# Attention and mixture-of-experts layer in fp32: other order of loads, weight splits and rotations in the first four slots

## Chip, cores and metric

One core of a Trainium2 chip runs the whole program in one launch. The metric is the device time of a run in microseconds (us); lower is better. Engine names in the profile: PE is TensorE (PEld its weight loads), DVE is VectorE, ACT is ScalarE, POOL is GpSimd, SP is SyncE; SPq is SyncE's queue, from which nearly every transfer is issued.

## What is computed

`x` is 64 x 128 x 512, `ctx_512` is 64 x 128 x 128, all float32. Cut to what matters:

```python
hidden = layernorm(x)                                    # per row of 512
q_hk  = (hidden @ Wq.T).reshape(B, S, 16, 128)           # 16 heads
q_big = rope(einsum('bshk,hkq->bshq', q_hk, w_kc_q))     # 384 wide
kv_r  = rope(ctx_512)
q_r   = einsum('bshq,hqr->bhsr', q_big, W_qr)            # 64 wide
k_r   = einsum('bld,hdr->bhlr', kv_r, W_kr)
attn  = softmax(einsum('bhsr,bhlr->bhsl', q_r, k_r))
ctx   = einsum('bhsd,hkd->bhsk', einsum('bhsl,bld->bhsd', attn, kv_r), w_kc_kv)
x = x + ctx.reshape(B, S, 2048) @ Wo.T
x = x + moe(layernorm(x))        # 8 experts of width 128, top 2, bf16 weights
```

## The kernel before

The 64 sequences are worked on in 16 groups of 4 (512 columns to a matmul), the 16 heads in 8 pairs. One pair of one group is a **slot**; slot n has group `t.g = n // 8` and pair `t.p = n % 8`, and there are 128 attention slots. The work of a slot is pipelined over the slots behind it: queries (`query`) and their expansion (`expand`) in slot n, keys (`keys`) and reduced queries (`reduced_queries`) in slot n + 1, scores, softmax, transposes and context in slot n + 2, the output product in slot n + 3. The mixture of experts runs behind and after that. Below, query(2, 1) is side 1 (the second head) of the query product in slot 2, and so on.

Each fp32 product is made of three passes (`three_passes`, L1268 to L1270): every operand is split into a rounded part (`_hi`) and the rest (`_lo`). ScalarE makes the rounded copies, GpSimd or VectorE subtract for the rest. Group 0 also splits the weights: for pairs 0 to 7 the raw `wq` and `kcq` tiles are loaded (`load_wq` L333, `load_kcq` L345), rounded on ScalarE (`split_hi`, L735), subtracted on GpSimd (`split_lo`, L648, counted by `w_lo_done`), and stored split to DRAM (`store_wq` L351, `store_kcq` L355), from where later groups read both parts. A ring slot is loaded anew only when its store has landed. In the same slots `v_product` (L1291) makes the product of `kc_kv` and `wo` of each pair; its raw operands are `kc_kv_raw` and `wo_raw` (`load_v_raw`, L360, L361), and its result is split by `v_hi` (L743) and `v_lo` (L1102).

Nothing plans this at run time. Each engine has its own `slot(t)` function, a list of steps written out by hand, and takes them strictly in order; semaphores hold a step until what it reads is there. So one step that waits holds everything behind it on its engine, and on SyncE it holds the issue of every later transfer. The steps that the change touches:

- SyncE, prologue: identity, the 4 tiles of the first rows `xn`, weights, tables, `first_kv`. Slot 0 ends with `load_x_rows(1, 0)` (L403), slot 1 has `load_turned(1)` (L410, `x_turned`, 1024 KB), `load_kv(1)` (L393), and at its end the rest of `qr_w` (L536, 1344 KB) and the first `acc` (L379, 2 x 512 KB).
- SyncE, each of the first slots: `store_wq(pair + 1, 0)`, which waits for GpSimd's subtraction, stands ahead of `load_kcq(t, 0)`, which waits only for the expansion.
- VectorE: `row_stats` of group 1 (L950) reads `x_rows` and stands ahead of `rest_of_q(t, 0)` (L1107), the step that gives `q_lo`. `kvt_lo` (L1221) of group 0 stands ahead of `rope_last` and `rope_halves` (L1163, L1164) in slot 0.
- GpSimd: `rotate_context(0)` (L636 to L642) is in the prologue, ahead of slot 0. `add_turned` (L653, counted by `rot_sum`) finishes the rotation of queries.
- ScalarE: `exponentials` (L832), `take_q` (L827), `split_hi` and `take_k_r` (L845) share the engine in a fixed order. In a slot it is take_q(n, 0), split_hi(kcq side 1), exponentials 0, take_q(n, 1), split_hi(wq side 0 of the next pair), exponentials 1, `v_hi`, take_k_r.
- TensorE: query(0, 0) waits for all of `xt_hi` and all of `xt_lo`; `v_product(t, 1)` of slots 0 and 1 stands last in its slot.

```python
for j in range(QT):                       # expand, TensorE
    at_least(pe, rope_done, QT * (2 * t.n + side - 1) + max(j + 1, 2))
# reduced_queries, TensorE, slot 2
pe.wait_ge(qr_rest_loaded, 16)
pe.wait_ge(k_r_ready, t.n)
pe.wait_ge(rot_sum, 2 * QT * t.n)
```

Of the kernel before, what the change touches and what calls it, by code (L numbers as in the profile page):

```python
# [39 lines left out]
GB = 4  # L40
# [32 lines left out]
def layer_block(nc, x, x_turned, ctx_rows, ctx_turned, wq, kcq, qr, kr, kc_kv, wo, rope_q, rope_kv, rope_kv_t, ident_in, router_in, w13, w2, before_in,  # L73
                wq_split, kcq_split, v_split, attended, w13_b, w2_b, turned_rows, weight_rows, scale_rows, out):
    stack = ExitStack()
    with stack:
# [246 lines left out]
        def _(sp):  # L323
# [76 lines left out]
            def load_x_rows(g, half):  # L400
                sp.wait_ge(stats_done, GB * g + 2 * half)
                rows = slice(2 * half, 2 * half + 2)
                sp.dma_start(x_rows[:], x_groups[g][:, rows]).then_inc(x_loaded, 16)  # L403
# [53 lines left out]
            def slot(t):  # L457
# [38 lines left out]
                if t.drains():  # L496
                    return
                if t.p in (0, 2) and t.has_next_group() and t.n > 0:
                    load_x_rows(t.g + 1, t.p // 2)
# [4 lines left out]
                if t.n == 0:  # L504
                    sp.dma_start(qr_w[:, 0:2], qr[:, 0:2]).then_inc(qr_loaded, 16)
                if t.p == 5 and t.has_next_group():
                    load_scales(t.g + 1)
                if t.splits(0):
                    store_kcq(t.p, 1)
                if t.splits(-1):  # L510
                    store_wq(t.pair(-1), 0)
                if ends_group:
                    store_acc(t, 0)
                load_kcq(t, 0)
                if t.splits(-1):
                    store_wq(t.pair(-1), 1)
                    store_kcq(t.pair(-1), 0)
                if ends_group and t.has_group():
                    refill_acc(t, 0)
                if t.p == 1 and t.has_next_group():  # L520
                    load_turned(t.g + 1)
                if t.p == 1 and t.has_next_group():
                    load_kv(t.g + 1)
# [8 lines left out]
                if t.n == 0:  # L532
                    load_x_rows(1, 0)
                    load_v_raw(1)
                if t.n == 1:
                    sp.dma_start(qr_w[:, 2:H], qr[:, 2:H]).then_inc(qr_rest_loaded, 16)  # L536
                    for half in range(2):
                        load_acc(0, half)
                if t.splits(2) and t.splits(1) and t.n >= 3:
# [4 lines left out]
            sp.dma_start(ident[:], ident_in).then_inc(ident_loaded, 16)  # L544
            for b in range(GB):
                sp.dma_start(xn[:, b], x_groups[0][:, b]).then_inc(first_x_loaded[b], 16)
# [8 lines left out]
            sp.dma_start(tab_kv[:], rope_kv).then_inc(consts_loaded, 16)  # L555
            sp.dma_start(first_kv[:, 0], kv_groups[0]).then_inc(kv_loaded, 16)
            for side in range(2):
# [8 lines left out]
        def _(pool):  # L566
# [100 lines left out]
            def slot(t):  # L667
# [15 lines left out]
                if t.splits(0) and t.n > 0:  # L683
                    split_lo(t.p, 3)
                if t.runs(2):
                    scale_probs(t, 0)
                    scale_probs(t, 1)
                if t.splits(-1):
                    split_lo(t.pair(-1), 0)
                if t.runs(0):  # L690
                    add_turned_whole(t.n, 0, t.p % 2)
                if t.p == 7 and t.has_next_group():
                    rest_of_x(t.g + 1, 2)
                    rest_of_x(t.g + 1, 3)
                if t.runs(0):
                    add_turned_halves(t.n, 0, t.p % 2)
                if t.splits(-1):
                    split_lo(t.pair(-1), 1)
                    split_lo(t.pair(-1), 2)
# [24 lines left out]
            nc.gpsimd.tensor_tensor(kr_lo[:], kr_raw[:], kr_hi[:].bitcast(fp32), ALU.subtract).then_inc(kr_lo_done, 1)  # L724
            pool.wait_ge(consts_loaded, 32)
            rotate_context(0)
            over_slots(pool, slot)

        @block.scalar
        def _(act):  # L730
# [127 lines left out]
            def slot(t):  # L858
# [53 lines left out]
                if not t.queries_first():  # L912
                    take_q_r(t)
                if t.splits(-1):
                    split_hi(t.pair(-1), 2)
                if n in (0, 1):
                    v_hi(t, 1)
# [6 lines left out]
                if n == STEPS + 1:  # L924
                    silu_of(3)

            for b in range(2):
                first_x_norm(b)
# [13 lines left out]
        def _(dve):  # L942
# [172 lines left out]
            def rest_of_ctx(t, half):  # L1115
# [4 lines left out]
                                        ALU.subtract).then_inc(ctx_lo_done, 1)  # L1120

            def add_out(t, b):
                if not t.runs(3):
                    return
                if t.p == 3 and b % 2 == 0:
                    dve.wait_ge(acc_loaded[b // 2], 16 * (t.g + 1))
                dve.wait_ge(out_done, GB * (t.n - 3) + b + 1)
                nc.vector.tensor_tensor(acc[:, b], out_bank(t.n, b)[:], acc[:, b], ALU.add).then_inc(acc_added, 1)  # L1128
# [37 lines left out]
            def slot(t):  # L1166
# [51 lines left out]
                add_out(t, 3)  # L1218
                if p == 0 and t.has_group():
                    dve.wait_ge(kvt_hi_done, t.g + 1)  # L1220
                    nc.vector.tensor_tensor(kvt_lo[:], kvt[:, 0].rearrange("p b l -> p (b l)"), kvt_hi[:].bitcast(fp32),  # L1221
                                            ALU.subtract).then_inc(kvt_lo_done, 1)
                if p == 2 and t.has_group():
# [12 lines left out]
                if t.value_pair() is not None:  # L1236
                    v_lo(t, 1)
                if t.runs(2):
                    rest_of_ctx(t, 0)
                    rest_of_ctx(t, 1)  # L1240
# [23 lines left out]
        def _(pe):  # L1264
# [28 lines left out]
            def query(t, side):  # L1293
                if not t.runs(0):
                    return
                if t.p == 0 and side == 0:
                    pe.wait_ge(xt_hi_done, GB * (t.g + 1))
                    if t.g == 0:
                        pe.wait_ge(xt_lo_done, GB)
                    else:  # L1300
                        pe.wait_ge(x_rest_done, KT * t.g)
                if t.splits(0):
                    pe.wait_ge(w_lo_done, 4 * t.p + side + 1)
                else:
                    pe.wait_ge(wq_loaded[side], 16 * (t.n + 1))
                if side == 0:
                    at_least(pe, q_r_ready, t.n - 1)
                elif t.n >= 3:
                    pe.wait_ge(q_lo_done, 2 * t.n + 1)
                else:  # L1310
                    at_least(pe, q_lo_done, 2 * t.n)
                tile = [slice(k * K, (k + 1) * K) for k in range(KT)]
                last = three_passes(query_bank(t, side)[:], [((wq_ring[:, side, 0, tile[k]], wq_ring[:, side, 1, tile[k]]),
                                               (xt_hi[:, t.g % 2, k].rearrange("p b s -> p (b s)"),
                                                xt_lo[:, t.g % 2, k].rearrange("p b s -> p (b s)"))) for k in range(KT)])
                last.then_inc(q_done, 1)

            def expand(t, side):
# [7 lines left out]
                for j in range(QT):  # L1326

                    at_least(pe, rope_done, QT * (2 * t.n + side - 1) + max(j + 1, 2))
# [194 lines left out]
            def slot(t):  # L1523
# [52 lines left out]
                expand(t, 1)  # L1576
                if n in (0, 1):
                    v_product(t, 1)
# [108 lines left out]
```

## Time and profile before

| | us |
|---|---|
| median of 3 runs | 3287.03 (3285.74 to 3287.69) |
| the profiled execution, its own time | 3288.68 |
| its span | 3286.9 |
| TensorE busy in the span | 3255.6 (99%) |
| mean granted TensorE clock | 0.997 of full speed |

The span runs from the first to the last instruction of the core; 1.8 us of the profiled execution lie around it. Matmuls overlap in the records, so that the step from one to the next is shorter than the duration shown.

### The profile page before, as it was taken

How to read it: one execution, taken by the hardware profiler on the slowest of the kernel's cores; microseconds unless marked ns; L12 is line 12 of the kernel's file. 1: busy time of each engine (PE TensorE's matmuls, PEld its weight loads, DVE VectorE, ACT ScalarE, POOL GpSimd, SP SyncE). 2: the span in 40 equal slices, each digit the busy share in tenths (PEclk: the TensorE clock that was granted, in tenths of full speed). 3: DMA queues.
4: the chain of work that ended last, by engine and by line, in shares of the span. 5: the costliest groups of instructions: out<-in, count | busy, mean ns of one | idle time of the engine just before them, and what ended most of it. 6: DMA issues, size and time to landing. Idle time of an engine off the chain costs nothing.

```text
span 3286.9 us, 47021 instructions
## 1 busy us (share of the span) xinstructions
PE 3255.6 (99%) x17050; PEld 2364.1 (72%) x17050; DVE 2488.6 (76%) x4460; ACT 1266.4 (39%) x3590; POOL 1846.5 (56%) x1548
## 2 busy tenths in 40 slices
PE   6999999999999999999999999999999999999999
PEld 4777777777777777777777777777777777774444
DVE  5777878787877878787878778787878787764443
ACT  3443433434343434334343434343343434342322
POOL 5765646474655556464746555564647465435444
PEclk8999999999999999999999999999999999999999
DMA  6556554545445454545454454545454544537664
GB/s 230 206 195 211 163 197 139 184 155 188 157 159 186 150 180 148 198 139 184 155 190 156 158 187 149 181 148 197 141 184 154 190 157 129 174 146 294 231 224 160
DMA packets 182407, 581.47 MB, mean 177 GB/s; under 512 B 18849, under 2 KB 33313, under 8 KB 161441
## 3 DMA queue, kind: packets, MB, share of 16 engines
q1 hardware_dynamic: 179872, 575.30, 51.1%
q0 software_dynamic: 2304, 3.15, 0.7%
q8 instruction: 138, 2.26, 0.3%
q14 instruction: 93, 0.75, 0.1%
HBM read 516.19 MB, written 68.48 MB: 178 GB/s over the span
## 4 chain that ended last, share of the span: by engine, by line
PE 96%; POOL 1%; DVE 1%; DMA 1%; issue 0%; ACT 0%; SPq 0%; POOLq 0%
PE ps_q L1361 11%; PE ps_q L1268 8%; PE ps_q L1269 8%; PE ps_q L1270 8%; PE ps_out L1268 7%; PE ps_out L1270 7%; PE ps_out L1269 7%; PE ps_big L1268 5%; PE ps_big L1269 5%; PE ps_big L1270 5%; PE ps_big L1506 5%; PE ps_s L1378 4%; PE ps_s L1385 3%; PE ps_s L1268 2%; PE ps_s L1520 2%; PE ps_s L1270 2%
## 5 line engine op out<-in xcount | busy, mean ns | idle before, releaser
L653 POOL TENSOR_TENSOR rot<-rot,turned 128x512 f32<-128x512 f32 x768 | 980.8, 1291 | 1131.3 <-DVE turned L1164 966.9
L1128 DVE TENSOR_TENSOR acc<-ps_out,acc 128x512 f32<-128x512 f32 x507 | 350.5, 691 | 154.8 <-PE ps_out L1270 142.0
L832 ACT ACTIVATE probs<-ps_s,neg_max 128x128 f32<-128x128 f32 x1024 | 361.5, 371 | 175.0 <-DVE neg_max L1132 175.0
L827 ACT ACTIVATE q_hi<-ps_q 128x512 fp32r<-128x512 f32 x253 | 151.6, 599 | 714.6 <-PE ps_q L1270 714.6
L1268 PE MATMUL ps_out<-v_ring,ctx_hi 128*128 128x512 f32 x1014 | 408.1, 402 | 0.4 <-DVE acc L1128 0.4
L1270 PE MATMUL ps_out<-v_ring,ctx_lo 128*128 128x512 f32 x1014 | 396.3, 391 | 0.0
L1268 PE MATMUL ps_q<-xt_hi,wq_ring 128*128 128x512 f32 x1012 | 395.0, 390 | 0.9 <-ACT xt_hi L747 0.9
L1269 PE MATMUL ps_out<-v_ring,ctx_hi 128*128 128x512 f32 x1014 | 395.8, 390 | 0.0
L1269 PE MATMUL ps_q<-xt_lo,wq_ring 128*128 128x512 f32 x1012 | 393.9, 389 | 0.0
L1270 PE MATMUL ps_q<-xt_hi,wq_ring 128*128 128x512 f32 x1012 | 393.8, 389 | 0.0
L1361 PE MATMUL ps_q<-rot,qr_w 128*64 128x512 f32 x1536 | 360.0, 604 | 11.2 <-issue 10.3
L1107 DVE TENSOR_TENSOR q_lo<-ps_q,q_hi 128x512 fp32r<-128x512 f32 x253 | 174.8, 691 | 237.7 <-ACT q_hi L827 237.7
L664 POOL TENSOR_TENSOR probs<-probs,inv_sum 128x512 f32<-128x512 f32 x256 | 266.5, 1041 | 87.3 <-DVE inv_sum L1137 87.0
L1268 PE MATMUL ps_big<-q_hi,kcq_ring 128*128 128x512 f32 x768 | 301.8, 393 | 9.1 <-DVE q_lo L1107 4.5
L1269 PE MATMUL ps_big<-q_lo,kcq_ring 128*128 128x512 f32 x768 | 301.0, 392 | 0.0
L1270 PE MATMUL ps_big<-q_hi,kcq_ring 128*128 128x512 f32 x768 | 299.5, 390 | 0.0
L1118 DVE TENSOR_TENSOR ctx_lo<-ps_s,ctx_hi 128x512 fp32r<-128x512 f32 x256 | 168.8, 688 | 143.0 <-ACT ctx_hi L855 139.6
L626 POOL TENSOR_TENSOR hidden<-gated,wide 128x512 bf16<-128x512 f32 x128 | 162.7, 1272 | 168.7 <-DVE gated L1086 165.0
L1361 PEld LDWEIGHTS ps_q<-rot,qr_w 128*64 128x64 f32 x1536 | 99.8, 137 | 184.1 <-issue 184.1
L1268 PEld LDWEIGHTS ps_out<-v_ring,ctx_hi 128*128 128x128 f32 x1014 | 190.5, 188 | 54.7 <-issue 11.7
L1268 PEld LDWEIGHTS ps_q<-xt_hi,wq_ring 128*128 128x128 f32 x1012 | 190.0, 188 | 41.8 <-ACT xt_hi L747 1.1
L1270 PEld LDWEIGHTS ps_out<-v_ring,ctx_lo 128*128 128x128 f32 x1014 | 190.3, 188 | 40.9
(175 smaller groups left out, 6614.3 us busy)
## 6 DMA issues: line engine op xcount, KB each, us to landing
wq_ring<-wq_split SPq DMA_DIRECT2D x240, 512.0 KB, 3.3
v_ring<-v_split SPq DMA_DIRECT2D x120, 1024.0 KB, 4.8
kcq_ring<-kcq_split SPq DMA_DIRECT2D x240, 384.0 KB, 3.0
wide<-weight_rows SPq DMA_DIRECT2D x16, 2048.0 KB, 9.0
acc<-x_dram SPq DMA_DIRECT2D x32, 512.0 KB, 4.0
attended<-acc SPq DMA_DIRECT2D x32, 512.0 KB, 5.1
y<-attended SPq DMA_DIRECT2D x16, 1024.0 KB, 6.2
kept<-attended SPq DMA_DIRECT2D x16, 1024.0 KB, 11.3
```

The costliest lines, as they stand in the source:

```text
L626: nc.gpsimd.tensor_tensor(hidden[g % 2][:, e].rearrange("p b s -> p (b s)"), gated[:, u % 2], wide[g % 2][:, e], ALU.mult).then_inc(hidden ...
L653: nc.gpsimd.tensor_tensor(rot[:, at, j], rot[:, at, j], turned[:, j], ALU.add).then_inc(rot_sum, 1)
L664: nc.gpsimd.tensor_tensor(probs[:, side], probs[:, side], inv_sum[:, side].unsqueeze(2).broadcast_to([P, GB, P]), ALU.mult).then_inc(probs ...
L832: last = nc.scalar.activation(probs[:, side, b], ps_s[side][:, b * P:(b + 1) * P], ACT.Exp, bias=neg_max[:, side, b:b + 1], accum_out=row_ ...
L1107: nc.vector.tensor_tensor(q_lo[:, side], query_bank(t, side)[:], q_hi[:, side].bitcast(fp32), ALU.subtract).then_inc(q_lo_done, 1)
L1118: nc.vector.tensor_tensor(ctx_lo[:, rows].rearrange("p b h s -> p (b h s)"), ps_s[half][:], ctx_hi[:, rows].rearrange("p b h s -> p (b h s ...
L1128: nc.vector.tensor_tensor(acc[:, b], out_bank(t.n, b)[:], acc[:, b], ALU.add).then_inc(acc_added, 1)
L1268: nc.tensor.matmul(out, w_hi, x_hi, start=i == 0, stop=False)
L1269: nc.tensor.matmul(out, w_hi, x_lo, start=False, stop=False)
L1270: last = nc.tensor.matmul(out, w_lo, x_hi, start=False, stop=i == len(pairs) - 1)
L1361: last = nc.tensor.matmul(ps_q[side * R:(side + 1) * R, :], qr_w[:, 2 * t.pair(1) + side, j], rot[:, at, j].rearrange("p b s -> p (b s)"), ...
L1506: last = nc.tensor.matmul(ps[u % 2][:], w13_e[:, e, which, k], rows_e[g % 2][:, k], start=k == 0, stop=k == KT - 1)
```

## The change

All edits lie ahead of slot 4:

1. The tiles 2 and 3 of the first rows are issued from ScalarE's queue, ahead of its first activation, instead of SyncE's.
2. query(0, 0) makes its 8 passes that need only `xt_hi` first, and waits for `xt_lo` behind them.
3. SyncE: `first_kv` moves from the prologue into slot 0, behind `load_kcq(0, 0)`. `load_x_rows(1, 0)` moves up within slot 0, behind the first `qr_w`. In slots 0 to 2 `load_kcq(t, 0)` no longer stands behind `store_wq(pair + 1, 0)`. The rest of `qr_w` moves from the end of slot 1 to the middle of slot 1, ahead of that slot's stores. The first `acc` loads and `load_x_rows(1, 1)` move to the middle of slot 2, `load_kv(1)` to the end of slot 2, `load_turned(1)` to the end of slot 3.
4. GpSimd: `rotate_context(0)` moves from the prologue into slot 1, behind split_lo(pair 1, kcq side 1); in slot 0 split_lo(pair 1, wq side 1) moves ahead of `add_turned_halves`.
5. VectorE: `kvt_lo` of group 0 moves to behind `rope_halves` and `v_lo(0, 1)`.
6. TensorE and ScalarE: `v_product(0, 1)` moves from the end of slot 0 to ahead of the third part of expand(0, 1), and its `v_hi` to ahead of the split of `kcq`.

```diff
 # SyncE, slot
-                if t.p in (0, 2) and t.has_next_group() and t.n > 0:
+                if t.p in (0, 2) and t.has_next_group() and t.n > 2:
                     load_x_rows(t.g + 1, t.p // 2)
...
                     sp.dma_start(qr_w[:, 0:2], qr[:, 0:2]).then_inc(qr_loaded, 16)
+                    load_x_rows(1, 0)
...
-                if t.splits(-1):
+                if t.splits(-1) and t.n > 2:
                     store_wq(t.pair(-1), 0)
...
                 load_kcq(t, 0)
+                if t.n == 0:
+                    sp.dma_start(first_kv[:, 0], kv_groups[0]).then_inc(kv_loaded, 16)
+                if t.n == 1:
+                    sp.dma_start(qr_w[:, 2:H], qr[:, 2:H]).then_inc(qr_rest_loaded, 16)
+                if t.n == 2:
+                    for half in range(2):
+                        load_acc(0, half)
+                    load_x_rows(1, 1)
+                if t.splits(-1) and t.n <= 2:
+                    store_wq(t.pair(-1), 0)
...
-                if t.p == 1 and t.has_next_group():
+                if t.p == 1 and t.has_next_group() and t.g > 0:
                     load_turned(t.g + 1)
-                if t.p == 1 and t.has_next_group():
                     load_kv(t.g + 1)
...
                 if t.n == 0:
-                    load_x_rows(1, 0)
                     load_v_raw(1)
-                if t.n == 1:
-                    sp.dma_start(qr_w[:, 2:H], qr[:, 2:H]).then_inc(qr_rest_loaded, 16)
-                    for half in range(2):
-                        load_acc(0, half)
+                if t.n == 2:
+                    load_kv(1)
+                if t.n == 3:
+                    load_turned(1)
 # GpSimd, slot
+                if t.n == 1:
+                    pool.wait_ge(consts_loaded, 32)
+                    rotate_context(0)
...
+                if t.n == 0:
+                    split_lo(t.pair(-1), 1)
...
+                if t.splits(-1) and t.n > 0:
+                    split_lo(t.pair(-1), 1)
                 if t.splits(-1):
-                    split_lo(t.pair(-1), 1)
                     split_lo(t.pair(-1), 2)
 # ScalarE, ahead of the first activation
+            for b in range(2, GB):
+                nc.scalar.dma_start(xn[:, b], x_groups[0][:, b]).then_inc(first_x_loaded[b], 16)
 # VectorE, slot
-                if p == 0 and t.has_group():
+                if p == 0 and t.has_group() and n > 0:
+                    rest_of_kvt(t)
...
+                if n == 0:
+                    rest_of_kvt(t)
 # TensorE, query and expand
+                if t.written_out and t.n == 0 and side == 0:
+                    out = query_bank(t, side)[:]
+                    for k in range(KT):
+                        columns = xt_hi[:, 0, k].rearrange("p b s -> p (b s)")
+                        nc.tensor.matmul(out, wq_ring[:, side, 0, tile[k]], columns, start=k == 0, stop=False)
+                        nc.tensor.matmul(out, wq_ring[:, side, 1, tile[k]], columns, start=False, stop=False)
+                    pe.wait_ge(xt_lo_done, GB)
...
+                    if t.written_out and t.n == 0 and side == 1 and j == 2:
+                        v_product(t, 1)
```

## Rows read from the trace of the kernel before

**Rows 1.** The page: busy time of the engines, shares of the last chain.
```profile
PE 3255.6 (99%) x17050; PEld 2364.1 (72%) x17050; DVE 2488.6 (76%) x4460; ACT 1266.4 (39%) x3590; POOL 1846.5 (56%) x1548
...
PE 96%; POOL 1%; DVE 1%; DMA 1%; issue 0%; ACT 0%; SPq 0%; POOLq 0%
```
**Rows 2.** Stretches: busy us (instructions) by engine, then PEclk, DMA share, GB/s.
```profile
0.00:105.00 105.00, 79.69 (x355) 56.95 (x356) 61.15 (x116) 37.10 (x87) 62.23 (x59) 0.92 0.61 217
105.00:3200.00 3095.00, 3093.25 (x16315) 2269.84 (x16314) 2392.03 (x4290) 1211.44 (x3473) 1746.12 (x1460) 1.00 0.52 176
...
65.00:68.00 3.00, 0.00 (x0) 0.00 (x0) 0.00 (x0) 0.00 (x0) 0.00 (x0) 0.70 1.06 387
...
108.00:111.00 3.00, 3.00 (x24) 2.34 (x25) 1.40 (x3) 0.60 (x1) 2.92 (x5) 1.00 1.12 419
```
**Rows 3.** Timeline of PE: start, duration, what; in brackets idle before it.
```profile
13.58 0.47 PE L1268 MATMUL ps_q<-xt_hi,wq_ring 128*128 128x512 f32 x1 [0.87 <-ACT xt_hi L747]
...
26.80 0.50 PE L1268 MATMUL ps_big<-q_hi,kcq_ring 128*128 128x512 f32 x1 [1.99 <-DVE turned L1164]
...
32.11 0.50 PE L1268 MATMUL ps_out<-xt_hi,wq_ring 128*128 128x512 f32 x1 [0.73 <-POOL wq_ring L648]
...
39.63 0.79 PE L1268 MATMUL ps_big<-q_hi,kcq_ring 128*128 128x512 f32 x1 [4.51 <-DVE q_lo L1107]
...
47.11 2.79 PE L1361 MATMUL ps_q<-rot,qr_w 128*64 128x512 f32 x12 [0.73 <-issue]
...
72.08 4.94 PE L1361 MATMUL ps_q<-rot,qr_w 128*64 128x512 f32 x12 [9.53 <-issue]
...
81.05 0.50 PE L1268 MATMUL ps_big<-q_hi,kcq_ring 128*128 128x512 f32 x1 [1.60 <-DVE turned L1164]
```
**Rows 4.** Chain that ended last, in order of time, 0 to 130 us.
```profile
2.13 4.68 DMA xn<-x_dram
...
33.92 4.34 DMA x_rows<-x_dram
...
40.42 0.43 PE ps_big L1269
...
54.90 9.30 DMA qr_w<-qr_dram
...
81.55 0.23 PE ps_big L1269
...
112.56 5.17 DMA wq_ring_raw<-wq_dram
```
**Rows 5.** Timeline of SyncE's queue: transfers issued.
```profile
57.48 2.73 SPq L333 DMA_DIRECT2D wq_ring_raw<-wq_dram  x2
```
**Rows 6.** Timeline of ScalarE in slot 2.
```profile
60.97 0.53 ACT L735 ACTIVATE kcq_ring<-kcq_ring_raw 128x384 fp32r<-128x384 f32 x1 [4.54 <-DMA kcq_ring_raw<-kcq_dram]
...
62.77 0.60 ACT L827 ACTIVATE q_hi<-ps_out 128x512 fp32r<-128x512 f32 x1
...
69.47 0.63 ACT L735 ACTIVATE wq_ring<-wq_ring_raw 128x512 fp32r<-128x512 f32 x1 [6.09 <-DMA wq_ring_raw<-wq_dram]
...
71.38 0.61 ACT L845 ACTIVATE k_r<-ps_q 128x512 f32<-128x512 f32 x1
```
**Rows 7.** Timeline of GpSimd in slot 0.
```profile
21.53 1.27 POOL L636 TENSOR_TENSOR kv_next<-first_kv,tab_kv 128x512 f32<-128x512 f32 x1
...
25.83 1.26 POOL L648 TENSOR_TENSOR wq_ring<-wq_ring_raw,wq_ring 128x512 fp32r<-128x512 f32 x1
27.05 3.77 POOL L653 TENSOR_TENSOR rot<-rot,turned 128x512 f32<-128x512 f32 x3
```
**Rows 8.** Transfers issued in 0 to 60 us: count, KB each, median us to landing.
```profile
kcq_ring_raw<-kcq_dram SPq DMA_DIRECT2D x6, 192.0 KB, 4.4
...
wo_raw<-wo_dram SPq DMA_DIRECT2D x2, 512.0 KB, 5.3
...
xn<-x_turned_dram SPq DMA_DIRECT2D x1, 1024.0 KB, 5.9
```

More of the change, by code:

```diff
@@ L544, in _ @@
             sp.dma_start(ident[:], ident_in).then_inc(ident_loaded, 16)
-            for b in range(GB):
+            for b in range(2):
                 sp.dma_start(xn[:, b], x_groups[0][:, b]).then_inc(first_x_loaded[b], 16)
@@ L555, in _ @@
             sp.dma_start(tab_kv[:], rope_kv).then_inc(consts_loaded, 16)
-            sp.dma_start(first_kv[:, 0], kv_groups[0]).then_inc(kv_loaded, 16)
             for side in range(2):
@@ L724, in _ @@
             nc.gpsimd.tensor_tensor(kr_lo[:], kr_raw[:], kr_hi[:].bitcast(fp32), ALU.subtract).then_inc(kr_lo_done, 1)
-            pool.wait_ge(consts_loaded, 32)
-            rotate_context(0)
             over_slots(pool, slot)
@@ L913, in slot @@
                     take_q_r(t)
+                if n == 0:
+                    v_hi(t, 1)
                 if t.splits(-1):
                     split_hi(t.pair(-1), 2)
-                if n in (0, 1):
+                if n == 1:
                     v_hi(t, 1)
@@ L1120, in rest_of_ctx, with rest_of_kvt @@
                                         ALU.subtract).then_inc(ctx_lo_done, 1)
+            def rest_of_kvt(t):
+                dve.wait_ge(kvt_hi_done, t.g + 1)
+                nc.vector.tensor_tensor(kvt_lo[:], kvt[:, 0].rearrange("p b l -> p (b l)"), kvt_hi[:].bitcast(fp32),
+                                        ALU.subtract).then_inc(kvt_lo_done, 1)
             def add_out(t, b):
@@ L1218, in slot @@
                 add_out(t, 3)
-                if p == 0 and t.has_group():
-                    dve.wait_ge(kvt_hi_done, t.g + 1)
-                    nc.vector.tensor_tensor(kvt_lo[:], kvt[:, 0].rearrange("p b l -> p (b l)"), kvt_hi[:].bitcast(fp32),
-                                            ALU.subtract).then_inc(kvt_lo_done, 1)
+                if p == 0 and t.has_group() and n > 0:
+                    rest_of_kvt(t)
                 if p == 2 and t.has_group():
@@ L1237, in slot @@
                     v_lo(t, 1)
+                if n == 0:
+                    rest_of_kvt(t)
                 if t.runs(2):
@@ L1297, in query @@
                     pe.wait_ge(xt_hi_done, GB * (t.g + 1))
-                    if t.g == 0:
-                        pe.wait_ge(xt_lo_done, GB)
-                    else:
+                    if t.g > 0:
                         pe.wait_ge(x_rest_done, KT * t.g)
@@ L1312, in query @@
                 tile = [slice(k * K, (k + 1) * K) for k in range(KT)]
+                if t.written_out and t.n == 0 and side == 0:
[5 more added lines that the diff above has]
+                    pe.wait_ge(xt_lo_done, GB)
+                    for k in range(KT):
+                        last = nc.tensor.matmul(out, wq_ring[:, side, 0, tile[k]], xt_lo[:, 0, k].rearrange("p b s -> p (b s)"),
+                                                start=False, stop=k == KT - 1)
+                    last.then_inc(q_done, 1)
+                    return
                 last = three_passes(query_bank(t, side)[:], [((wq_ring[:, side, 0, tile[k]], wq_ring[:, side, 1, tile[k]]),
@@ L1576, in slot @@
                 expand(t, 1)
-                if n in (0, 1):
+                if n == 1:
                     v_product(t, 1)
```

## The prediction, written before the changed kernel ran

> **What bounds the kernel now.** I read the page first. TensorE is busy for 99% of the span, and 96% of the chain that ended last is TensorE's [rows 1]. So only TensorE's idle time, or its slow clock, can be won or lost. The table of stretches says where that idle time lies. From 105 to 3200 us TensorE idles 3095.0 - 3093.3 = 1.8 us at a full clock. From 0 to 105 us it idles 105.0 - 79.7 = 25.3 us at a mean clock of 0.92 [rows 2]. This is just the stretch that the change touches. A microsecond won there should reach the end, as no other engine has a deadline behind it.
>
> The timeline of TensorE gives the waits one by one [rows 3]: 0.87 us ahead of the first query, 1.99 in expand(0, 1), 0.73 ahead of query(1, 1), 4.51 ahead of expand(1, 0), 0.73 and then 9.53 ahead of the two first reduced_queries, 1.60 in expand(2, 1). Two of them also cost clock. Behind the wait of 4.51 us a matmul steps at 0.43 us, where it steps at 0.23 elsewhere [rows 4]. That is the lower of the two levels, 1.2 GHz against 2.4. Behind the 9.53 us the twelve matmuls of reduced_queries take 4.94 us where they took 2.79 before [rows 3]; in 65 to 68 us TensorE did nothing and the clock fell to a mean of 0.70 [rows 2]. Waits of 2 us and less show no such fall.
>
> What the two long waits wait for is seen on the queues.
> - 4.51 us: released by q_lo on VectorE [rows 3]. VectorE was held ahead of it by the statistics of x_rows, whose transfer was issued only at 33.92 and landed 4.34 us later [rows 4].
> - 9.53 us: the chain puts 9.30 us on the 1344 KB of qr_w, issued at 54.90, landed at 64.2 [rows 4]. But TensorE started only at 72.08. The last condition was k_r, copied at 71.38 to 71.99 on ScalarE, and ScalarE had stood 6.09 us for a raw wq tile [rows 6]. That tile was issued from 57.48 on [rows 5], behind x_turned, kv, qr_w, acc and x_rows. Together these are 1024 + 256 + 1344 + 1024 + 512 = 4160 KB, which at the 387 GB/s of 65 to 68 us [rows 2] is 11 us. The queue of transfers is the cause.
>
> **The change, step by step.** I place TensorE's work anew, with the durations of the rows.
>
> *Start.* query(0, 0) no longer waits for xt_lo ahead of its first pass; the eight passes without it take 8 x 0.23 = 1.8 us and cover VectorE's last subtractions. At most the 0.87 us is won; a row tile that lands late bounds it from below (next paragraph). I take -0.8.
>
> *First rows from ScalarE's queue.* The third tile was issued at 2.13 and landed 4.68 us later [rows 4], which is much for 256 KB: it shared the DMA engines with the weights issued behind it. Issued 1 to 2 us earlier it frees VectorE earlier, but the chain through GpSimd's power stays, so a gain is at most some 0.2 us. A loss: two tiles more share the engines with tile 1, and 512 KB at 387 GB/s are 1.35 us. I take 0, and keep -0.2 and +1.35 as bounds. The Trainium skill ("DMA: Bandwidth & Descriptors", Issuing engines are not separate DMA queues) says that transfers of all issuing engines interleave on the same 16 DMA engines and a second issuer saves only issue time; by that rule alone this edit would be worth nothing or the loss, and the sum would be up to 1.35 us higher.
>
> *Slot 0.* kvt_lo leaves the way of rope_halves, and v_product(0, 1) goes into the gap ahead of the third part of expand(0, 1). Of the 1.99 us about 0.3 stays: -1.7. kvt_lo is needed only by keys(1), over 8 us later.
>
> *query(1, 1).* It waited 0.73 us for GpSimd, which did rotate_context from 21.53 to 25.83 [rows 7]. Without that (4.3 us) and with the split ahead of the last rotation, the subtraction is done about 2 us ahead of its use: -0.7. The 4.3 us go to slot 1. There GpSimd waits for rope_halves anyway, and then has rotation and split_lo(2, 0) done at about 40.6, while I place query(2, 0) at 43.6. If that cover of 3 us were gone, up to 1.3 us would come back.
>
> *expand(1, 0).* x_rows is now issued at about 19.3 instead of 33.92. Even the longest bound, 8 us, has it there before VectorE comes to it at about 29.5. q_lo is then ready before query(1, 1) ends: -4.5. The clock doesn't fall, so that the work up to the next wait at 46.4 loses its excess. It took 39.63 to 46.38 = 6.75 us; at 0.23 us a pass and with the two-pass v_product it would be 4.0: -2.8.
>
> *A new wait: v_product(1, 0).* TensorE comes to it at about 33.6, 10 us earlier than before, and needs wo_raw. SyncE issues that behind store_kcq(1, 0), which waits for GpSimd: from 21.5 on a split (1.26), two rotations (2.5), a split, a rotation, a kcq split (1.0), to 28.7 [rows 7]; then four issues, to 30.0. At 5.3 us to landing [rows 8] it is there at 35.3: a wait of 1.7 us, and v_hi and k_r behind it on ScalarE leave another 0.7. Instead of 0.73 I have 2.4: +1.7. Bounds: 0.5 (transfers land in 4 us) and 3.
>
> *reduced_queries(2).* qr_w's rest is issued at about 36 and needs 9.3 us: there by 45.4, needed at 53. The wait becomes one of ScalarE's row of steps. load_kcq(1, 1) is issued behind store_kcq(2, 0) at about 47.1 and lands after 4.4 us [rows 8], at 51.5, or after some 3.5, now that little is queued. From its split to the end of the next q_hi ScalarE takes 60.97 to 63.37 = 2.4 us, and from split_hi(3, 0) to the end of k_r 69.47 to 71.99 = 2.5 us [rows 6]. So k_r is ready at 50.7 + 4.9 = 55.6 to 56.4. TensorE is free at about 53.2. The wait is some 2.8 us (2.4 to 3.2) instead of 9.53: -6.7. The wait of 4.51 us cost clock and those up to 2 us did not; 2.8 is nearer to the latter, so I take the full clock: -2.1, with 0 as the other bound.
>
> *expand(2, 1).* Same order, the wait stays at 1.6 to 2.0: +0.3.
>
> *Slots 3 and 4.* load_kv(1), 256 KB, comes behind the kcq load: +0.2. load_turned(1), 1024 KB, is now issued at the end of slot 3, ahead of kc_kv, wo, kvt and the wq tile of 112.56, and there the DMA engines are already full: 419 GB/s in 108 to 111 us [rows 2]. The chain that ended last runs through just this wq tile, 5.17 us to landing [rows 4]; ScalarE has its split ahead of exponentials 1. Nothing hides it. 1.05 MB at 387 GB/s is +2.7. Bounds: 0 (the queue drains first) and 2.7 for each of two waits.
>
> Sum: -0.8 - 1.7 - 0.7 - 4.5 - 2.8 + 1.7 - 6.7 - 2.1 + 0.3 + 0.2 + 2.7 = -14.4 us. Against the profiled execution's own time, 3288.7, that is 3274.3. That execution lies 1.7 us above the median of the runs, 3287.0, so I forecast 3272.6.
>
> **The rivals.** Below 6.6 us (0.2%) either way a measurement of this kernel doesn't tell a change from none.
> - *The moved 1 MB is hidden in slots 3 and 4.* For it: x_turned landed in 5.9 us even in the full queue [rows 8]. Against it: the chain through the wq tile. -14.4 - 2.7, and with the shorter bounds of the new waits -17 to -20: 3267 to 3270. Chance 0.18.
> - *The first rows come later* by 1.35 instead of the 0.8 won, the rule of the page above: 3274.7. Against it: the issue of both pairs runs in parallel, and the third tile's 4.68 us end earlier. 0.07.
> - *Slot 2's wait stays long.* If qr_w's 1344 KB, which now stand ahead of three stores and two weight tiles, delay kcq and wq tiles by 3.5 us, the wait is 6.3 and the clock falls: 3.5 + 2.1 = 5.6 less: 3278. For it: the same transfers made 12 us of queue before. Against it: over 10 us lie between them now. 0.13.
> - *Given back.* The backlog isn't removed but moved: if the 1280 KB delay slots 4, 5 and 6 by 2.7 us each (+5.4 more) and one fall of the clock (+2.8) comes with it, the gain is 14.4 - 8.2 = 6: 3281, no difference. 0.07.
> - *Slower.* One mechanism: the queue never drains before slot 10, because each of slots 4 to 9 splits and stores weights. Each slot's wq tile is then late by the 1280 KB, 3.4 us, and a 3.4 us wait seven times (slots 3 to 9) is 24 us against 17.3 won (the sum without slots 3 and 4): +6.5 or more with a fall of the clock, 3294. It decides from 5 slots on. Against it: the mean DMA share from 105 us on is 0.52 [rows 2]. 0.05.
>
> **How the numbers follow.** Forecast (3270 to 3275.5): 0.50. The time predicted is its middle, 3272.6. The range of 3266.5 to 3280 holds it, the hidden case, the late first rows and the long wait, 0.88 in all, and no bound of a single cost leaves it. Faster 0.88, same 0.07, slower 0.05.
>
> **What would show it.** In the profile after: the waits of 4.51 and 9.53 us gone, and the clock at full speed from 14 us on; a wait of 1 to 3 us at v_product(1, 0), released by wo_raw; 2.4 to 3.2 us ahead of reduced_queries(2), with k_r last; the third part of expand(2, 1) at about 62.5 us instead of 81.05; and 2 to 3 us of idle in slot 4, with ScalarE held by the wq tile. The prediction is wrong if the clock still falls before 80 us, if slots 4 to 9 show new waits of ScalarE for raw weight tiles, or if the first query starts later than 13.58.

## The result: 11.4 us faster, and the profile after

| | before | changed |
|---|---|---|
| median of 7 runs, us | 3285.96 (3284.77 to 3287.69) | 3274.55 (3273.14 to 3277.93) |
| span of the profiled execution | 3286.9 | 3272.9 |
| its own time | 3288.68 | 3274.82 |

The ratio is 0.9967 with a 95% interval of 0.9955 to 0.9978: 7 to 15 us faster. The forecast was 3272.6 in a range of 3266.5 to 3280, with 14.4 us won. Of the 3.0 us between the two gains, 1.1 come from before itself: its median of 7 runs is 3285.96, that of the first 3, from which the forecast was taken, 3287.03. Between the two profiled executions the gain is 3288.68 - 3274.82 = 13.9 us.

The stretches of the changed kernel answer to [rows 2]: from 0 to 105 us TensorE now idles 11.6 us instead of 25.3, but from 105 to 3200 it idles 4.4 instead of 1.8. So the change wins in the first slots and gives a little back behind 105 us. The three last rows are two stretches with a slow clock, the second in slot 4.

```profile
0.00:105.00 105.00, 93.38 (x441) 68.89 (x441) 71.92 (x132) 42.19 (x106) 74.98 (x70) 0.98 0.74 257
105.00:3200.00 3095.00, 3090.61 (x16288) 2262.08 (x16288) 2387.31 (x4287) 1207.80 (x3461) 1738.87 (x1453) 1.00 0.52 175
...
36.00:39.00 3.00, 2.17 (x4) 1.13 (x5) 1.91 (x4) 0.98 (x2) 2.92 (x5) 0.68 1.10 375
...
108.00:111.00 3.00, 2.45 (x4) 0.62 (x6) 2.97 (x6) 0.53 (x1) 2.32 (x2) 0.63 0.71 246
111.00:114.00 3.00, 3.00 (x13) 0.72 (x9) 1.98 (x3) 0.07 (x1) 1.62 (x2) 0.80 0.00 0
```

The timeline of TensorE in the changed kernel, with the same columns as [rows 3]:

```profile
3.92 4.53 PE L1296 MATMUL ps_big<-ident 128*128 128x128 f32 x20 [3.92 <-DMA ident<-ident_dram]
9.76 1.12 PE L1304 MATMUL ps_rows<-ident,xn 128*128 128x128 f32 x4 [1.31 <-ACT xn L776]
...
14.18 0.50 PE L1336 MATMUL ps_q<-xt_hi,wq_ring 128*128 128x512 f32 x1
...
36.83 1.79 PE L1312 MATMUL ps_rows<-wo_raw,kc_kv_raw 128*128 128x512 f32 x2 [1.88 <-DMA wo_raw<-wo_dram]
...
40.63 2.80 PE L1393 MATMUL ps_q<-rot,qr_w 128*64 128x512 f32 x12 [0.73 <-issue]
...
56.81 2.79 PE L1393 MATMUL ps_q<-rot,qr_w 128*64 128x512 f32 x12 [0.73 <-issue]
...
63.62 0.50 PE L1289 MATMUL ps_big<-q_hi,kcq_ring 128*128 128x512 f32 x1 [1.60 <-DVE turned L1185]
...
106.70 0.66 PE L1417 MATMUL ps_s<-ident,probs 128*128 128x128 f32 x4 [1.60 <-POOL probs L672]
108.55 1.89 PE L1312 MATMUL ps_rows<-wo_raw,kc_kv_raw 128*128 128x512 f32 x2 [1.19 <-DVE v_ring L1118]
...
110.36 3.68 PE L1393 MATMUL ps_q<-rot,qr_w 128*64 128x512 f32 x12
113.97 0.38 PE L1289 MATMUL ps_s<-pt_hi,kv_hi 128*128 128x256 f32 x1
```

The same place in slot 4 before, without a wait ahead of it:

```profile
124.07 2.79 PE L1361 MATMUL ps_q<-rot,qr_w 128*64 128x512 f32 x12
126.80 0.39 PE L1268 MATMUL ps_s<-pt_hi,kv_hi 128*128 128x256 f32 x1
```

Read as landmarks against [rows 3], this is a balance of the change:

| landmark | before | after | gain so far |
|---|---|---|---|
| first query | 13.58 | 14.18 | -0.6 |
| reduced_queries(1) | 47.11 | 40.63 | 6.5 |
| reduced_queries(2) | 72.08 | 56.81 | 15.3 |
| third part of expand(2, 1) | 81.05 | 63.62 | 17.4 |
| context product of slot 4 | 126.80 | 113.97 | 12.8 |
| last group of matmuls | 3280.82 | 3267.85 | 13.0 |

The waits of 4.51 and 9.53 us are gone. Behind slot 4 the gain hardly moves any more (12.8 to 13.0), as TensorE alone bounds the rest. The span lost 14.0 us; a further 1 us lies behind the last matmul.

The chain that ended last in the changed kernel names two transfers that [rows 4] did not, and the wq tile again:

```profile
1.66 4.64 DMA xn<-x_dram
...
31.87 4.82 DMA wo_raw<-wo_dram
...
95.17 8.10 DMA wq_ring_raw<-wq_dram
```

The wq tile of slot 4 took 5.17 us before and takes 8.10 now, 2.9 us more.

### The profile page after: what moved, and what is told of

Read it like the earlier page. It is cut to its first block, busy times and chain, and to the rows that moved or that the text cites. A ratio compares the mean times of both kernels' runs of the same rounds, so it can differ in the third digit from the quotient of the medians.

```text
span 3272.9 us, 47021 instructions
## 1 busy us (share of the span) xinstructions
PE 3253.7 (99%) x17050; PEld 2362.4 (72%) x17050; DVE 2487.8 (76%) x4460; ACT 1264.3 (39%) x3590; POOL 1845.5 (56%) x1548
## 3 DMA queue, kind: packets, MB, share of 16 engines
q0 software_dynamic: 2304, 3.15, 0.7%
## 4 chain that ended last, share of the span: by engine, by line
PE 97%; POOL 1%; DVE 1%; DMA 1%; ACT 0%; issue 0%; SPq 0%; POOLq 0%
PE ps_q L1393 11%; PE ps_q L1289 8%; PE ps_q L1290 8%; PE ps_q L1291 8%; PE ps_out L1289 7%; PE ps_out L1291 7%; PE ps_out L1290 7%; PE ps_big L1289 5%; PE ps_big L1290 5%; PE ps_big L1291 5%; PE ps_big L1538 5%; PE ps_s L1410 4%; PE ps_s L1417 3%; PE ps_s L1289 2%; PE ps_s L1552 2%; PE ps_s L1291 2%
```

## The experiments

Landmarks in us; "expand" is the third part of expand(2, 1), "context" the context product of slot 4. The times of before, the changed kernel, e4, e10, e12 and e13 are medians, the others one execution; landmarks are of one profile each. Two profiles of one kernel differ too: e11 and e12 by 1.55 us at expand, the changed kernel and e13 by 0.24. So a difference of landmarks under some 1.5 us is not shown by one pair of profiles.

| kernel | first query | reduced(1) | reduced(2) | expand | context | time |
|---|---|---|---|---|---|---|
| before | 13.58 | 47.11 | 72.08 | 81.05 | 126.80 | 3285.96 |
| changed | 14.18 | 40.63 | 56.81 | 63.62 | 113.97 | 3274.55 |
| e1_rows_sp | 12.73 | 38.41 | 55.67 | 62.49 | 113.64 | 3274.27 |
| e2_turned_mid | 14.37 | 39.27 | 56.05 | 62.86 | 108.66 | 3270.43 |
| e3_wo_early | 14.62 | 37.90 | 56.55 | 63.36 | 112.03 | 3272.70 |
| e4_three | 12.85 | 36.75 | 55.41 | 63.92 | 109.62 | 3270.20 |
| e5_loads_alone | 13.20 | 46.77 | 62.94 | 69.75 | 118.07 | 3278.55 |
| e6_xrows_alone | 13.05 | 41.75 | 66.43 | 74.63 | 120.42 | 3282.13 |
| e7_rotation_back | 14.53 | 44.76 | 62.70 | 69.51 | 118.20 | 3278.83 |
| e9_act_behind_ident | 14.95 | 40.38 | 59.13 | 65.94 | 117.77 | 3278.71 |
| e10_slot2 | 12.64 | 36.37 | 52.61 | 60.87 | 106.68 | 3267.89 |
| e11_kcq_first | 13.02 | 36.61 | 53.12 | 59.94 | 105.72 | 3266.48 |
| e12_best (the kernel of e11) | 13.57 | 38.22 | 54.68 | 61.49 | 107.27 | 3267.43 |
| e13_after_again (the changed kernel) | 13.90 | 40.39 | 56.57 | 63.38 | 113.69 | 3274.63 |

### Which edits win: loads and x_rows alone, on the kernel before

```diff
 # e5: SyncE; only the transfers of slots 1 to 3 move (qr_w, acc, x_rows(1, 1), kv(1), x_turned)
+                if t.n == 1:
+                    sp.dma_start(qr_w[:, 2:H], qr[:, 2:H])...     # behind load_kcq(t, 0)
 # e6: SyncE; only this
                     sp.dma_start(qr_w[:, 0:2], qr[:, 0:2]).then_inc(qr_loaded, 16)
+                    load_x_rows(1, 0)
```

> The kernel before with only the moved transfers of slots 1 to 3 (rest of qr_w to the middle of slot 1; acc and x_rows(1, 1) to slot 2; kv(1) to the end of slot 2; x_turned to the end of slot 3). Theory (two separate costs, each with its own transfer): the wait of 4.51 us at 39.63 stays, the wait of 9.53 us at 72.08 falls to 1 to 3 us at a full clock, so the third part of expand(2, 1), 81.05, is 9 to 12 us earlier; slot 4 gives back 3 to 5 us; time 5 to 9 us under before. Rival (one chain: ScalarE's wq tile is late because of the first wait as well): less than 5 us earlier at that point.

> The kernel before with only load_x_rows(1, 0) moved up within slot 0. Theory: the wait of 4.51 us at 39.63 and the slow clock behind it go, reduced_queries(1), 47.11, is 3 to 7 us earlier, and the queue of transfers of slots 1 and 2 shifts with it, so that 4 to 6 us are left at 81.05. Rival: the kcq tile, issued at 27.54, and GpSimd hold expand(1, 0) nearly as long, and less than 2 us are left.

The timeline of TensorE in e5 keeps the first long wait and loses the second:

```profile
39.59 0.80 PE L1273 MATMUL ps_big<-q_hi,kcq_ring 128*128 128x512 f32 x1 [4.46 <-DVE q_lo L1112]
...
62.94 2.79 PE L1366 MATMUL ps_q<-rot,qr_w 128*64 128x512 f32 x12 [0.73 <-issue]
```

In e6 it is the other way round:

```profile
36.16 0.50 PE L1268 MATMUL ps_big<-q_hi,kcq_ring 128*128 128x512 f32 x1 [1.17 <-DVE q_lo L1107]
...
66.43 4.18 PE L1361 MATMUL ps_q<-rot,qr_w 128*64 128x512 f32 x12 [9.25 <-issue]
```

At expand e5 wins 81.05 - 69.75 = 11.3 us and e6 6.4 us. Both rivals fall: each long wait has its own transfer, and each goes without the other. Their sum of 17.7 is close to what the changed kernel wins there, 17.4, but that doesn't show that the edits add: e7 below has both moves and all other edits but one, and wins only 11.5. The two moves were not run together without the rest. e5 also has a loss in slot 4, smaller than the 3 to 5 us expected: from expand to context it takes 48.3 us, against 45.75 before.

### The first rows on ScalarE's queue

```diff
 # e1: SyncE issues all four again; ScalarE none
-            for b in range(2):
+            for b in range(GB):
                 sp.dma_start(xn[:, b], x_groups[0][:, b]).then_inc(first_x_loaded[b], 16)
 # e9: ScalarE, ahead of its two transfers
+            act.wait_ge(ident_loaded, 16)
```

> The changed kernel with tiles 2 and 3 of the first rows issued from SyncE again, behind tiles 0 and 1. Theory (the two tiles share the DMA engines with the identity and with tiles 0 and 1 and delay them): the identity lands at 2.6 instead of 3.9 us, the first row transpose starts at 8.5 instead of 9.76, the first query at about 12.8 instead of 14.18, and the third part of expand(2, 1), 63.62, is 1.2 to 1.5 us earlier. Rival (the late identity is another thing, such as the first use of a queue): the identity stays at 3.9, and the third part of expand(2, 1) stays within 0.3 us.

> The changed kernel with ScalarE waiting for the identity to land before it issues tiles 2 and 3. Theory (the bytes of the two tiles stand in the way of the identity and tiles 0 and 1): the identity lands at 2.6 us again; tiles 2 and 3 now come behind the weights and land at 7.5 to 8, so that the first query starts at 13.5 to 14.5. Rival (using ScalarE's queue at all costs the 1.3 us): the identity is at 3.9 still.

In the changed kernel ScalarE issues its two tiles at 0.74 us, beside the identity (0.75) and ahead of tiles 0 and 1 (1.19 on); in e9 only at 2.57. The first statistics on VectorE show when tile 0 has landed, in the changed kernel and in e1:

```profile
0.74 0.90 ACTq L942 DMA_DIRECT2D xn<-x_dram  x2
5.37 0.69 DVE L966 BATCH_NORM_STATS2 stats<-xn 128x6 f32<-128x512 f32 x1 [5.37 <-DMA xn<-x_dram]
...
3.96 1.40 DVE L964 BATCH_NORM_STATS2 stats<-xn 128x6 f32<-128x512 f32 x2 [3.96 <-DMA xn<-x_dram]
```

e1: the identity lands at 2.60 us and the first transpose starts at 8.11 instead of 9.76. expand comes 1.1 us earlier, a little less than the 1.2 to 1.5 expected; part of its lead ahead of slot 2 is that its clock didn't fall in slot 1. e9: the identity is at 2.59 with ScalarE's queue still in use, so it isn't the use of that queue that costs, but the two tiles in flight beside the identity and tiles 0 and 1. The transpose waits for the normalised rows, so it is tile 0 that matters, 1.4 us later. The first query of e9 is at 14.95, later than the 13.5 to 14.5 expected. The timeline of VectorE in e9 shows why. Tile 0 is there at 3.96 as in e1, but the statistics of tile 2 stand ahead of the shift of tile 0, and wait for their late tile:

```profile
3.96 0.69 DVE L967 BATCH_NORM_STATS2 stats<-xn 128x6 f32<-128x512 f32 x1 [3.96 <-DMA xn<-x_dram]
...
8.00 0.69 DVE L967 BATCH_NORM_STATS2 stats<-xn 128x6 f32<-128x512 f32 x1 [1.57 <-DMA xn<-x_dram]
8.61 0.14 DVE L981 SCALAR_TENSOR_TENSOR scales<-mean,scales 128x2 f32<-128x2 f32 x1
```

The Trainium skill ("DMA: Bandwidth & Descriptors", Issuing engines are not separate DMA queues) says that the transfers of all issuing engines interleave on the same 16 DMA engines. The trace agrees, and here the urgent ones paid: tile 0 is there at 5.37 us with ScalarE's two in flight, and at 3.96 without. e1's whole time, one execution of 3274.27, isn't better, though. In its slot 4 the clock fell for longer (0.71, 0.50 and 0.65 in 105 to 114 us, reduced_queries(4) 4.93 us), which took the 1.1 us.

### The moved 1 MB in slot 4

```diff
 # e2: SyncE
-                if t.n == 3:
-                    load_turned(1)              # behind load_kcq(3, 1)
...
+                if t.n == 3:
+                    load_turned(1)              # behind load_kcq(3, 0)
```

> The changed kernel with load_turned(1) issued in the middle of slot 3, behind load_kcq(3, 0) at about 82 us, where the DMA engines idle, instead of at its end. Theory (the 1 MB stands ahead of the wq tile of slot 4): the wq tile issued at 95.17 lands in about 5.2 us instead of 8.1, the two waits of TensorE in slot 4 (1.60 and 1.19) and the slow clock behind them go, and the context product of slot 4, 113.97, is 4.6 us earlier. Rival (the wait is due to the loads of kcq, v and kvt in that stretch): at most 1 us earlier.

SyncE's queue and TensorE's timeline in e2:

```profile
81.26 1.16 SPq L410 DMA_DIRECT2D xn<-x_turned_dram  x1
```

```profile
104.88 1.12 PE L1312 MATMUL ps_rows<-wo_raw,kc_kv_raw 128*128 128x512 f32 x2 [0.22 <-DVE v_ring L1118]
105.93 2.79 PE L1393 MATMUL ps_q<-rot,qr_w 128*64 128x512 f32 x12
```

The wq tile of slot 4, in the chain that ended last in e2:

```profile
94.36 5.24 DMA wq_ring_raw<-wq_dram
```

In the changed kernel the DMA engines were busy to 0.67, 0.06 and 0.16 in the three stretches of 3 us from 81 to 90 us. Issued there, the same megabyte costs nothing. The wq tile of slot 4 lands in 5.2 us, the waits go from 2.8 to 0.2, and from expand to context e2 takes 45.8 us where the changed kernel takes 50.35: 4.55 us won. So x_turned was the whole cause of the loss of slot 4.

### The new wait of slot 1, and what follows it

```diff
 # e3: SyncE, slot 0
-                if t.n == 0:
-                    load_v_raw(1)               # behind load_kcq(0, 1)
...
+                if t.n == 0:
+                    load_v_raw(1)               # ahead of store_wq(pair 1, side 1)
```

> The changed kernel with load_v_raw(1) ahead of store_wq(pair 1, side 1), so that it is issued at about 26.5 instead of 31.3 us. Theory: wo_raw is there before TensorE comes to v_product(1, 0) at 34.9; the wait of 1.88 us and the slow clock behind it (some 1.5 us) go, and reduced_queries(1), 40.63, starts 2.5 to 3.4 us earlier. How much of it is left at reduced_queries(2), 56.81, tells whether ScalarE's order of steps there takes it back: theory, at least 2 us are left; rival, ScalarE and the kcq tile of slot 2 hold k_r at 56.1, and less than 1 us is left.

The wait for wo_raw is gone and reduced_queries(1) starts 2.7 us earlier; but then:

```profile
56.55 2.80 PE L1393 MATMUL ps_q<-rot,qr_w 128*64 128x512 f32 x12 [3.17 <-issue]
```

Only 0.26 us of the 2.7 is left. The rival won: in slot 2 something else sets the time of k_r. In e3 ScalarE stood 4.38 us for the kcq tile there and copied k_r at 55.81, in the changed kernel at 56.11, just behind the end of keys(2) on TensorE.

> All three together. If the three costs are separate: third part of expand(2, 1) 3.5 to 4.5 us earlier than 63.62, context product of slot 4 8 to 9 us earlier than 113.97, and the time 8 to 9 us under the changed kernel's 3274.55, so 3265.5 to 3267 (ratio to before 0.9938 to 0.9942). If ScalarE takes the early part back in slot 2: 3268 to 3270.

e4_three measured 3270.20 us (3270.12 to 3271.2), ratio 0.9952 (0.9938 to 0.9965), a little above the 3268 to 3270 expected if ScalarE takes the early part back. It starts 1.3 us earlier than the changed kernel and is 3.9 us ahead at reduced_queries(1), but waits 3.15 us ahead of reduced_queries(2). The clock falls there, and at expand it is 0.3 us behind. It keeps only the gain of slot 4. So the gains of e1 and e3 don't add to it. Its queues show why: ScalarE stands 4.37 us for the kcq tile of slot 2, and that tile was issued only at 47.39, behind stores that wait for GpSimd's subtractions.

```profile
46.97 0.32 SPq L355 DMA_DIRECT2D kcq_split<-kcq_ring  x1
47.39 0.41 SPq L345 DMA_DIRECT2D kcq_ring_raw<-kcq_dram  x1
```

```profile
50.51 0.53 ACT L747 ACTIVATE kcq_ring<-kcq_ring_raw 128x384 fp32r<-128x384 f32 x1 [4.37 <-DMA kcq_ring_raw<-kcq_dram]
...
54.67 0.64 ACT L857 ACTIVATE k_r<-ps_q 128x512 f32<-128x512 f32 x1
```

```profile
55.41 4.49 PE L1391 MATMUL ps_q<-rot,qr_w 128*64 128x512 f32 x12 [3.15 <-issue]
```

### The rotation on GpSimd

```diff
 # e7: GpSimd, end of the prologue again (and first_kv's load in SyncE's prologue)
+            pool.wait_ge(consts_loaded, 32)
+            rotate_context(0)
             over_slots(pool, slot)
```

> The changed kernel with rotate_context(0) and its load back in the prologue. The step priced its move at 0.7 us won ahead of query(1, 1) and nothing lost in slot 1. Theory of the prediction: a wait of 0.5 to 2 us returns ahead of query(1, 1), and the third part of expand(2, 1), 63.62, is up to 1.5 us later. Rival (the 4 us on GpSimd in slot 1 set the issue of the kcq tile at 47.80 and so k_r in slot 2): it is earlier at 63.62, by up to 1 us, in spite of the wait.

The wait ahead of query(1, 1) is back, 1.16 us, but both prices fall: expand is 5.9 us later, not up to 1.5, and not earlier. The timeline of TensorE in e7, and the issue of wo_raw on SyncE's queue:

```profile
28.47 0.50 PE L1287 MATMUL ps_q<-xt_hi,wq_ring 128*128 128x512 f32 x1 [0.82 <-POOL wq_ring L655]
...
32.64 0.50 PE L1287 MATMUL ps_out<-xt_hi,wq_ring 128*128 128x512 f32 x1 [1.16 <-POOL wq_ring L655]
...
41.10 1.64 PE L1310 MATMUL ps_rows<-wo_raw,kc_kv_raw 128*128 128x512 f32 x2 [3.37 <-DMA wo_raw<-wo_dram]
...
44.76 4.56 PE L1391 MATMUL ps_q<-rot,qr_w 128*64 128x512 f32 x12 [0.73 <-issue]
```

```profile
36.20 0.55 SPq L361 DMA_DIRECT2D wo_raw<-wo_dram  x1
```

The 4 us on GpSimd delay not only the two subtractions that TensorE waits for, but through store_kcq(1, 0) the issue of wo_raw, 36.20 instead of 31.87. reduced_queries(1) starts 4.1 us later and then runs for 4.56 us, 1.8 longer, at the slow clock; together that is the 5.9. So the worth of an edit hangs on the others: e6 wins 6.4 us with the rotation still in the prologue, and next to the other edits putting it back there costs 5.9.

### Slot 2 mended

```diff
 # e10 and e11, on e4_three: SyncE, slot 1
+                if t.n == 1:
+                    load_kcq(t, 1)              # ahead of store_wq(pair 2, side 1)
 # e10 only: ScalarE, slot 2
+                if n == 2:
+                    take_k_r(t)                 # ahead of split_hi(3, 0) and exponentials 1
```

> The version with all three mends (e4_three), and in slot 1 load_kcq(1, 1) ahead of store_wq(pair 2, side 1), and in slot 2 take_k_r ahead of split_hi(3, 0) and exponentials 1 on ScalarE. Theory (in slot 2 ScalarE's row of steps, with the kcq tile ahead of it, takes back what is won earlier): the kcq tile is there before the maxima, k_r is ready right behind keys(2), the wait of 3.15 us ahead of reduced_queries(2) falls under 1 us, and the third part of expand(2, 1), at 63.92 in e4_three, is 3 to 5.5 us earlier; time 3264.5 to 3267.5. Rival (the wait moves to the transposes, which need exponentials 1): less than 2 us earlier.

> As e10_slot2, but only the kcq tile is issued earlier, ScalarE's order is as before. Theory: exponentials 0 starts at about 49 instead of 50.9, but split_hi(3, 0) then waits for the wq tile, which lands at about 52; k_r is 0.5 to 1.5 us earlier than at 54.7. Rival (the kcq tile alone was the cause): 2 us earlier.

The lines of k_r and of reduced_queries(2) in e11:

```profile
52.42 0.61 ACT L860 ACTIVATE k_r<-ps_q 128x512 f32<-128x512 f32 x1
```

```profile
53.12 2.79 PE L1394 MATMUL ps_q<-rot,qr_w 128*64 128x512 f32 x12 [0.99 <-issue]
```

e11: k_r comes at 52.42 instead of 54.67, 2.25 us earlier. That is the rival's number: the kcq tile alone was the cause. expand is at 59.94, 4.0 us earlier than in e4_three, as the clock doesn't fall either. e10 wins 3.05 us at expand, at the lower edge of the 3 to 5.5 expected, and measured 3267.89 us (3267.71 to 3270.12), ratio 0.9944 (0.9931 to 0.9958), a little above its 3264.5 to 3267.5. Its wait ahead of reduced_queries(2) is 0.73. Its k_r comes earlier still, but exponentials 1 come later, and the waits move into expand(2, 1), 0.69 and 2.10 us:

```profile
57.15 0.47 PE L1292 MATMUL ps_big<-q_hi,kcq_ring 128*128 128x512 f32 x1 [0.69 <-DVE turned L1178]
60.87 0.51 PE L1292 MATMUL ps_big<-q_hi,kcq_ring 128*128 128x512 f32 x1 [2.10 <-DVE turned L1188]
```

> The kernel of e11_kcq_first again, timed. One run and its profile gave 3266.48 us with no fall of the clock. Theory (its slot 2 wait of 0.99 us and slot 4 wait of 0.17 us leave nothing that costs clock): 3265.5 to 3268, ratio to before 0.9935 to 0.9945, with a spread under 1.5 us. Rival (the one run was lucky): as e10_slot2, 3268 to 3270.

> The changed kernel again, on the same chip as e12_best, for a second profile. Theory (the waits of slot 1 and slot 4 are the same in each execution, and whether the clock falls behind them differs): waits of 1.5 to 2 us at v_product(1, 0) and of 1.6 and 1.2 us in slot 4 again; the reduced_queries of slot 4 take anything from 2.8 to 5 us; runs between 3273 and 3278. Rival (the fall is fixed by the waits): the same 3.68 us and the same slow keys(1).

e12_best, the kernel of e11 again, measured 3267.43 us (3266.98 to 3268.44), ratio 0.9941 (0.9929 to 0.9954). On the same chip the changed kernel measured 3274.63 (3273.5 to 3277.92), ratio 0.9964 (0.9951 to 0.9978). So the three mends and the earlier kcq tile are worth 7 us more, and the spread is 1.5 us instead of 4.4. In e13's profile the waits are nearly the same as in the changed kernel's (1.98, then 1.64 and 1.19), and the clock fell at both places again, so the two profiles of this kernel don't show whether it falls each time:

```profile
36.65 1.73 PE L1312 MATMUL ps_rows<-wo_raw,kc_kv_raw 128*128 128x512 f32 x2 [1.98 <-DMA wo_raw<-wo_dram]
...
108.27 1.72 PE L1312 MATMUL ps_rows<-wo_raw,kc_kv_raw 128*128 128x512 f32 x2 [1.19 <-DVE v_ring L1118]
109.92 3.84 PE L1393 MATMUL ps_q<-rot,qr_w 128*64 128x512 f32 x12
```

## Why the prediction was right, and where it was not

The time lies in the band given as most likely. The two long waits and the transfer that costs in slot 4 carried it, and they were seen rightly. Two of its own signs of being wrong came all the same: the first query started at 14.18, later than 13.58, and the clock fell before 80 us (0.68 in 36 to 39 us). That the number held in spite of them is in part luck, as the next points show.

- **Bound.** Right: only the first slots changed, and what was won there reached the last matmul (12.8 us in slot 4, 13.0 at the end).
- **Start, -0.8 and 0 for the issuer.** Mis-sized: +0.6 measured, +0.3 in e13. The step that said of the first rows "I take 0, and keep -0.2 and +1.35 as bounds" had its upper bound come true: the identity was 1.35 us later (2.57 to 3.92), the first transpose 1.27. What the new order of passes wins is also less than 0.87: from the first transpose to the first query it took 5.1 us before and 4.8 in e5 and e6, with the old order, and 4.6 in e1 and 4.4 in the changed kernel, with the new one. The rival of the late first rows named the mechanism and was given 0.07. Its 3274.7 stands next to the measured 3274.55, but not for its reason: the slot 2 wait hid most of the late start, as the next points show.
- **4.51 and 9.53 us.** Right, and e5 and e6 show each alone. The clock of the second came back too (2.79 us for reduced_queries(2)). Of the 2.8 us of clock put down to the first, the fall behind wo_raw took 1.3 back.
- **wo_raw.** The wait was right, 1.88 us against 1.7, with 0.73 behind it. What it missed is the clock: keys(1) stepped at 0.43 us, which cost about 1.3 us (from the wait's end to reduced_queries(1) 3.80 us, in e1 without the fall 2.53).
- **Wait ahead of reduced_queries(2), 2.8 us.** It was 0.73. k_r was ready at 56.7, near the placed 55.6 to 56.4; TensorE came at 56.1 instead of 53.2, for the late start and the slow clock. So the errors of the steps ahead were absorbed by the wait: e3, which came 2.7 us earlier, waited 3.17 there. The sum up to here, -17.3, met the measured -17.4 because the start and the clock were forecast 1.4 and 1.3 us too good, and the wait 2.1 us too long. That is luck. The reason for a full clock there, that 2.8 us is nearer to 2 than to 4.51, does not hold: behind 3.15 us in e4 the clock fell, behind 3.17 in e3 it did not. The "about 62.5" given for expand was my placing; the sum gives 63.75, and 63.62 was measured.
- **rotate_context, -0.7.** Mis-sized. As I priced it, only query(1, 1) gained. In e7 the move is worth 5.9 us at expand, because GpSimd's subtractions release SyncE's stores and with them every transfer behind. With such a price for one edit the other terms are not the worth of their edits each by itself; only the balance of all was measured.
- **kvt_lo and v_product(0, 1), -1.7.** Not tried alone. The wait of 1.99 us in expand(0, 1) is gone. The second matmul of query(1, 0) starts at 27.36 in the changed kernel and at 28.69 before, 1.3 us earlier, with a first query 0.6 later; 1.9 won between them is near the priced term.
- **Slots 3 and 4, +2.9.** The mechanism and the transfer were right: waits of 2.8 us instead of 2.7. Slot 3 lost nothing of its 0.2. But the loss was 4.6, as the clock fell behind these waits as well, 1.8 us that I had not priced. So the gain at the last matmul is 13.0 and not 14.4; a further 1 us behind it makes 14.0 for the span and 13.9 for the profiled execution.
- **The rival *Slower*** counted splits and stores of weights in slots 4 to 9. Group 0 has 8 pairs, so that none comes after slot 7. In the changed kernel ScalarE waits longer for a raw wq tile in slot 4 alone, 4.16 us instead of 1.11.

## What to carry to other kernels

Find the queue position before the bytes: a transfer waits for all that its issuing engine waits for, so a store that hangs on a slow engine should not stand ahead of a load that hangs on nothing. Put big transfers with no early reader into a stretch where the DMA engines idle, not behind the last small urgent one, and issue nothing beside the very first transfers that the first step doesn't need. When several waits lie in a row, mend them together and look at the next common wait: winning 2.7 us ahead of it gave 0.26 until it was mended too. And price an edit with the others in place: the rotation was worth 0.7 us on paper and 5.9 next to them.

## What the runs showed of the hardware that was not expected

A short wait can cost clock, and its length alone doesn't tell whether it will. Behind the wait for wo_raw the clock fell in the changed kernel (1.88 us; mean 0.68 in 36 to 39 us), in e13, the same kernel (1.98 us; 0.66), and in e9 (1.92 us; 0.50 in 39 to 45 us, reduced_queries(1) 5.37 us). Behind 1.99 us at 26.8 before it did not [rows 3], nor in e2 behind 1.54 us. Ahead of reduced_queries(2) e3 waited 3.17 us and kept the clock (1.00 in 54 to 60 us, 2.80 us for the product), e4 waited 3.15 us and did not (0.54 in 57 to 60 us, 4.49 us). In slot 4 waits of 1.6 and 1.2 us left reduced_queries(4) at 2.79 us in e7, 2.80 in e3, 3.68 and 3.84 in the two profiles of the changed kernel and 4.96 in e9. What else decides is not shown.

The runs of the changed kernel spread over 4.8 and 4.4 us, those of e4, e10 and e12 over 1.1, 2.4 and 1.5. In both sets of the changed kernel the slowest run, 3277.93 and 3277.92 us, has the lowest mean clock, 0.997 against 0.998 or 0.999, which fits a part of the clock in the spread. More is not shown: a run of 3276.79 has 0.999.

Transfers in flight beside the first ones delay them: with 512 KB issued at 0.74 us the 64 KB of the identity, issued at 0.75, landed at 3.58 to 4.12 us in five profiles, without it at 2.55 to 2.72 in nine. The first transpose came at 9.33 to 10.05 us in those five, and at 8.07 to 8.76 in the nine, but for e9, where the two tiles came late themselves (9.65).
